# Row normalisation of the second attention moved from VectorE to GpSimd

### What does this kernel compute?

```python
def _layernorm(x, axis=-1, eps=1e-05):
    m = jnp.mean(x, axis=axis, keepdims=True)
    v = jnp.var(x, axis=axis, keepdims=True)
    return (x - m) / jnp.sqrt(v + eps)
...
x = x + _L0_xattn_ref(_layernorm(x), ctx, ctx, Wq, Wk, Wv, Wo)   # with rotary embedding
x = x + _L0_ffn_ref(_layernorm(x), ...)                          # shared expert + top 2 of 8
x = x + _L1_xattn_ref(_layernorm(x), ctx, w_q, w_k, w_v, w_o)    # 16 heads of 8
x = x + _L1_ffn_ref(_layernorm(x), ...)                          # top 1 of 8
```

### What was edited?

A GpSimd version of `norm` is added to GpSimd's list, and VectorE's list keeps its own only in the first attention (`l == 0`). The steps are the same on both engines. In GpSimd's step the pieces now come in this order: split of the maxima, values, low parts, inverse deviation, normalisation, gathers. The waits and the semaphore that is raised are the same.

```diff
@@ gpsimd
+                    def norm(g, half):
+                        pool.wait_ge(s["mv"], GB * (g + 1))
+                        pool.wait_ge(s["rstd"], g + 1)
+                        wait(pool, s["xn_tr"], g)
+                        for j in (2 * half, 2 * half + 1):
+                            last = nc.gpsimd.tensor_scalar(self.xn[:, j * P:(j + 1) * P], self.x[:, GB * g + j],
+                                                           mv[:, g % 2, j, 0:1], rstd[:, g % 2, j:j + 1], ALU.subtract, ALU.mult)
+                        last.then_inc(s["xn"], 1)
+
...
                         g = at(t, STAT_AT + 5)
                         if g is not None:
                             inverse_std(g)
+                        for half in range(2):
+                            g = at(t, NORM_AT + 2 * half)
+                            if l == 1 and g is not None:
+                                norm(g, half)
                         if l == 1 and HALF <= t + GATHER < B:
                             gather(t + GATHER)
@@ vector
                         for half in range(2):
                             g = at(t, NORM_AT + 2 * half)
-                            if g is not None:
+                            if l == 0 and g is not None:
                                 norm(g, half)
```

### What did one profiled run look like?

The page is one execution under the profiler, slowest core; times in us unless marked ns, Lnnn a source line. Parts: engine busy times, 40 slices in busy tenths (PEclk is TensorE's granted clock), DMA queues, the critical chain, the costliest instruction groups (busy, mean ns, idle before and its releaser), DMA issues. The chain is left out here.

```text
span 675.8 us, 20547 instructions
## 1 busy us (share of the span) xinstructions
PE 602.5 (89%) x7240; PEld 462.6 (68%) x7240; DVE 459.9 (68%) x1195; ACT 376.5 (56%) x740; POOL 293.5 (43%) x477
## 2 busy tenths in 40 slices
PE   6889999989789999999999997957888888978997
PEld 6546666666567777999999997734566665644553
DVE  6569888899447136666667775338799977845663
ACT  5327888787533343555555552425677777743443
POOL 6666666541411777740047501377774332112100
PEclk9879999999979999999999998966899999986999
DMA  6465544451054113432234412464443331000011
GB/s 201 132 169 150 153 125 127 129 142 45 3 140 182 52 55 98 128 103 60 81 104 116 121 46 83 135 173 117 121 137 98 85 95 51 5 3 0 32 48 47
DMA packets 75684, 65.75 MB, mean 97 GB/s; under 512 B 11313, under 2 KB 66754, under 8 KB 75586
## 3 DMA queue, kind: packets, MB, share of 16 engines
q1 hardware_dynamic: 61074, 50.80, 26.2%
q0 software_dynamic: 4096, 8.40, 4.3%
q10 hardware_dynamic: 10416, 5.25, 2.8%
HBM read 22.07 MB, written 16.65 MB: 57 GB/s over the span
## 5 line engine op out<-in xcount | busy, mean ns | idle before, releaser
L620 DVE TENSOR_REDUCE a_negmax<-psum 128x8 f32<-128x1024 f32 x128 | 156.2, 1220 | 34.1 <-PE psum L765 32.2
L493 ACT ACTIVATE temp<-psum 128x1024 f32<-128x1024 f32 x128 | 130.1, 1016 | 22.5 <-PE psum L777 21.0
L1433 PE MATMUL psum<-f_bxT,f_bw 128*128 128x128 f32 x624 | 82.4, 275 | 1.5 <-DVE f_bw L1284 1.5
L1447 PE MATMUL psum<-f_w,f_h 128*128 x624 | 82.3, 275 | 0.0
L1008 POOL DMA_INDIRECT xs<-scratch,slots x64 | 62.0, 968 | 41.9 <-DVE slots L1223 23.0
L1433 PEld LDWEIGHTS psum<-f_bxT,f_bw 128*128 128x128 f32 x624 | 75.8, 192 | 1.7 <-ACT f_bxT L1095 1.7
L765 PEld LDWEIGHTS psum<-k_stack,q_stack 62*128 62x128 bf16 x1024 | 30.2, 97 | 66.8 <-DVE a_negmax L620 50.6
L1447 PEld LDWEIGHTS psum<-f_w,f_h 128*128 128x128 f32 x624 | 75.9, 192 | 0.0
L792 PE MATMUL psum<-temp,a_v_st 128*18 128x128 f32 x2048 | 70.2, 278 | 4.5 <-ACT nmT L506 3.6
L765 PE MATMUL psum<-k_stack,q_stack 62*128 62x128 bf16 x1024 | 53.2, 226 | 17.9 <-DVE a_negmax L620 17.6
L1095 ACT ACTIVATE f_bxT<-psum,f_nw 128x128 f32<-128x128 f32 x78 | 28.7, 369 | 64.8 <-PE psum L1419 64.8
(11 more groups left out here) (196 smaller groups left out, 1137.3 us busy)
## 6 DMA issues: line engine op xcount, KB each, us to landing
k_stack<-a_k_parts SPq DMA_DIRECT2D x96, 128.0 KB, 2.8
q_stack<-a_q_parts SPq DMA_DIRECT2D x96, 128.0 KB, 2.4
xs<-zeros ACTq DMA_DIRECT2D x8, 640.0 KB, 4.8
f_w<-in_f_w SPq DMA_DIRECT2D x18, 256.0 KB, 5.0
scratch<-xs SPq DMA_DIRECT2D x18, 256.0 KB, 3.2
ys<-temp SPq DMA_DIRECT2D x18, 256.0 KB
scratch<-in_ctx SPq DMA_DIRECT2D x16, 256.0 KB
x<-in_x SPq DMA_DIRECT2D x8, 256.0 KB, 5.7
```

Of the source, the lines that this page charges most:

```text
L493: nc.scalar.activation(pt[:, b % 2, half].rearrange("p a b t -> p a (b t)"), ps[:, P2_BANK:P2_BANK + 2], ACT.Exp, scale=SCALE).then_inc(s[ ...
L620: nc.vector.tensor_reduce(negmax[:, b % 2, :, 4 * unit:4 * unit + 4], ps[:, bank:bank + 2].rearrange("p n (b t) -> p n b t", b=4), AX, ALU ...
L1433: last = nc.tensor.matmul(bank, bw[:, k % 2, bass.ts(hb, P)], bxT[:, k % 2], start=True, stop=True)
L1447: last = nc.tensor.matmul(bank, h[:, k % 2, 0, bass.ts(hb, P)], w2[:, e, bass.ts(hb, P)], start=hb == 0, stop=hb == HB - 1)
```

### How long did it take before?

| | before |
|---|---|
| median of 3 runs | 675.51 us (674.98 to 677.17) |
| profiled execution, its own time | 677.55 us |
| its span | 675.8 us |
| mean granted TensorE clock | 0.949 |
| TensorE busy | 602.5 us (89%) |
| VectorE busy | 459.9 us (68%) |
| ScalarE busy | 376.5 us (56%) |
| GpSimd busy | 293.5 us (43%) |

### What happened to the run time?

The edit cost 0.78% of the run time.

| | before | after |
|---|---|---|
| median | 676.86 us (12 runs, 672.05 to 679.46) | 681.87 us (12 runs, 678.39 to 684.78) |
| ratio | | 1.0078, 95% interval 1.0048 to 1.0108 |
| span of the profiled execution | 675.8 us | 678.6 us |
| GpSimd busy | 293.5 us | 317.1 us |
| VectorE busy | 459.9 us | 450.5 us |

What follows compares the result with a forecast made beforehand. VectorE, nearly full in the second attention, was taken to set part of the pace. After the gathers -2.0 us, during them -3 against +2, at the start +1.0: together -2.0, giving 673.5 us, range 669.5 to 679.0.

Steps and rivals of the forecast that it cites:

- the price of a tile: Normalisation on GpSimd in the second attention: estimated at 350 ns a tile, 0.7 us a pair, from its copy and subtraction.
- The price in late splits: During the gathers, a GpSimd pair delays its split of the maxima about 0.5 us every fourth step: +2 us.
- its way to be wrong: GpSimd takes 0.6 us a tile; eight late pairs cost about 0.9 us each against 3 us saved, near 680 us; slower 0.26.
- the forecast's own -2.0 and +1.0: After the gathers, five pairs freed on VectorE, about half on the path, -2.0 us; at the start, queueing on GpSimd, +1.0 us.
- The relief of VectorE: Second attention, 32 tile operations off VectorE: some -3 us during the gathers and -2.0 us after them.
- The 1.13 us stop on the chain: One VectorE pair with 1.13 us of issue inside, during GpSimd's 1.16 us subtraction: read as one engine holding the other, should vanish.
- The start: At the start of the second attention, normalisation now queues behind a subtraction on GpSimd: +1.0 us.

### Why was the prediction wrong?

The forecast was 673.5 us, faster by 2 us, within 669.5 to 679.0; the kernel takes 681.87 us, slower by 0.78% (5.3 us).

**The main cause of the outcome.** GpSimd takes 0.80 us for a tile, 1.6 us for a pair, and in the steps in which it also issues two indirect gathers it had no room for it (55.4 of 65.9 us busy in steps 0 to 12, 44.4 of 58.9 before). TensorE's transpose of the split row maxima then waited for GpSimd 8.5 us in steps 0 to 12, where it had not waited for it before, and the stretch between the row maxima of steps 0 and 31 grew from 137.7 to 145.4 us. With GpSimd's tiles placed in the gather steps alone (half of them) it grew by 7.4 us; with them only after the gathers it did not grow (137.2 us). With the operations added to GpSimd on constants, and nothing taken from VectorE, it grew by 8.7 us, so it is GpSimd's occupied time that costs.

**The step that failed: the price of a tile.** I estimated 350 ns from a copy of the same tile (299 ns) and a subtraction (297 ns per 128 columns). The operation measured 801 ns, 2.3 times my estimate. It differs from those rows in having two arithmetic steps with a value per partition each; which of these makes the price, no run shows. A row of the kernel before could have warned that GpSimd's price goes by the kind of operation and not by the columns alone, a power of 4 columns that took 1047 ns:

```profile
L386 POOL TENSOR_TENSOR a_rstd<-a_veps,half 128x4 f32<-128x4 f32 x8 | 8.4, 1047 | 0.7
```

The Trainium skill, "GPSIMD Engine Reference", section "Engine selection", calls operations of one input on GpSimd roughly line-rate. That does not hold for this form at 128 columns, the one size measured: the tile took 801 ns on GpSimd against about 295 ns a tile for an undisturbed pair on VectorE (0.59 us), and the measurement decides. The rule of the same page of the Trainium skill, VectorE rather than GpSimd for elementwise work, is borne out by this trace.

**The price in late splits.** GpSimd splits the row maxima, and TensorE transposes the split. The forecast saw that a split with 0.16 us to spare would be late, and put +2 us on it. With 1.6 us a pair it came to +8.7 us, measured with VectorE left as it was. The forecast had named this as its way to be wrong: 0.6 us a tile, near 680 us. (That sum, eight pairs at 0.9 us against 3 us, leaves out the forecast's own -2.0 and +1.0; with them it gives 678.7 us.) It should have had the larger chance, since no row priced that operation on GpSimd. It also charged only every fourth step, though a pair falls in every second. With the same tiles spread over three steps, 1, 2 and 1, the loss between the maxima was 3.9 us in place of 7.7, and none of it was left in steps 7 to 16 (42.3 us, 42.2 before, 45.0 with the change): there the loss went with the burst of subtraction and pair in one step. That is one trace; the runs of this kernel (ratio 1.0063, 1.0035 to 1.0091) cannot be told from those of the change. The other half lies in steps 0 to 7 and was not isolated; that GpSimd comes to step 0 with its list behind is my reading, from the chain of waits.

**The relief of VectorE.** The forecast put 5 us on it, 3 during the gathers and 2 after. With the normalisation left out on both engines the kernel was 4.5 us faster (ratio 0.9933), so the total was right for VectorE alone, and its parts were not far off, 2.3 us in steps 0 to 12 and 2.0 in steps 12 to 16. Its reason was only half right. The gain came from the pairs in which VectorE stood still for GpSimd (below), about 1 us each; the pairs without such a stop gained under 0.2 us each, and steps 16 to 31 took 59.8 us against 59.9. Of the 19 of 20 us that VectorE was busy at 490 to 530, these stops were about 1.8. Above all the relief did not simply add to GpSimd's price. Between the maxima the change stands only 1.0 us below the kernel that carries both engines' work, as TensorE was then held by GpSimd. The runs of those two kernels lie further apart (ratios 1.0078 and 1.0169), and their intervals do not touch, so some of the relief was left, but how much, 1 us or several, stays open.

**The 1.13 us stop on the chain.** The forecast read it as GpSimd holding VectorE up. The traces bear this out: VectorE's pair of tiles lasts 1.49 us in the four steps (9, 11, 13 and 15) in which GpSimd's subtraction of 1.16 us begins in it, and 0.57 to 0.60 us in eleven others; one pair, begun while a subtraction ran, took 0.96. Cut to 8 columns it still lasts 1.46 us, to just past the subtraction's end. The forecast read one such stop and took all 16 pairs as about 0.6 us. The Trainium skill, "SBUF — State Buffer", section "Who interferes with whom", says that VectorE's `tensor_scalar`, in its two-port modes, can take the port pair that it shares with GpSimd, and that whoever issues first keeps the other out for the whole instruction; the traces agree, in that the stop has the length of GpSimd's instruction and not of VectorE's. With the tiles moved it vanished from the normalisation, but a gated add on VectorE then took 1.11 us for 0.33 in one place.

**The start.** The forecast's +1.0 us was not there up to the first row maxima: from VectorE's first operation of this attention to them it took 32.2 us before and 31.6 after. TensorE waited 3.7 us for GpSimd's normalised tiles, and 1.1 us in place of 6.5 for a tile of ScalarE's behind them. But the queue on GpSimd was there, and it was paid later: the chain of waits lies on GpSimd from 428 to 458 us, and from the maxima of step 1 to those of step 2 it took 6.0 us for 4.0. With the first eight tiles left on VectorE that step took 4.0 us again.

### What carries over to other kernels?

Price an operation on another engine from the same operation there, and where no row has it, give the unfavourable price the larger chance: a copy (299 ns) did not price a two-step operation with scalars from memory (801 ns). Look at the slack of the engine that receives the work in the very steps that it lands in; here the same move was free after the gathers, where GpSimd had been busy 16.8 of 59.9 us, and cost 7.4 us in the steps with gathers. Relief on one engine and load on another need not add: here 4.4 us of relief and 8.7 of load gave 7.7 between the maxima.

### What did the runs show of the hardware?

A `tensor_scalar` of 128x128 f32 with two scalars per partition took GpSimd 782 to 922 ns (median 792), 2.6 times its copy of the same tile (306 ns). On VectorE the same operation hardly depended on its size here: two tiles of 128 columns took 0.59 us, two of 8 columns 0.47 us, and either took about 1.5 us when one of GpSimd's 1.16 us subtractions began before the second. Most of what the operation cost the kernel before was this stop: leaving the operation out gained 4.4 us between the maxima, 3.5 of them from step 9 to step 16, which hold its four stops of about 0.9 us each. The stop did not shrink with the columns.
